# First stage: kernel tables built as products of short power tables, with 64-column matrix products

### Which function is being tuned?

```python
def _L0_tok_ref(C, log_dt, log_w_real, w_imag, L):       # H, N, L = 256, 64, 512
    dt = jnp.exp(log_dt)
    Cc = C[..., 0] + 1j * C[..., 1]
    w = -jnp.exp(log_w_real) + 1j * w_imag
    dtA = w * dt[:, None]
    K = dtA[:, :, None] * jnp.arange(L)
    Cm = Cc * (jnp.exp(dtA) - 1.0) / w
    K = jnp.einsum('chn,hnl->chl', Cm, jnp.exp(K))
    return 2 * K.real
h = _L0_tok_ref(x, ...)                                  # 8 x 256 x 512
h = _layernorm(h + _L0_attn_ref(h, ...), axis=-1)        # attention stage
h = _layernorm(h + _L0_ffn_ref(h, ...), axis=-1)         # 64 experts, 8 of them for each token
return h
```

### What was edited?

The positions of a kernel table become powers of a base: l = 64 * a + 8 * u + v, and three tables of 8 powers each (of exp(dtA), of its 8th and of its 64th power, the last multiplied by the coefficients) are made in the preamble by complex squarings and products on VectorE, after sines and exponentials of the bases alone. In a block, ScalarE copies the slices of the tables (five copies of 128 elements per partition), VectorE and GpSimd each form one of two products V of the two short tables, and VectorE and GpSimd form G as before, with A now cut out of a power table. A, Tr and the partial product G1 lie in PSUM. Both V parts accumulate into the same sum; a product of TensorE has 64 columns in place of 32, and there are 32 products per block, as before. The sums are written into hT by four instructions per block in place of one.

The diff, cut:

```diff
@@ -90,43 +90,44 @@
...
+        x, near = sb("x", [P, 2, 4, SEQ]), sb("near", [P, 2, 4, SEQ])
+        mags = sb("mags", [P, 3, SEQ])
+        base = sb("base", [P, 3, 3, 2, SEQ])
+        powers = sb("powers", [P, 3, 2, K, SEQ])
+        prod = sb("prod", [P, 4, 6, SEQ])
+        Ti = sb("Ti", [P, 2, HB, K])
+        flat = prod[:].rearrange("p k a h -> p (k a h)")
+        V = flat[:, 0:4 * HB * FINE].rearrange("p (t v h f) -> p t v h f", t=2, v=2, f=FINE)
+        G = flat[:, 4 * HB * FINE:].rearrange("p (t h a c) -> p t h a c", t=2, h=HB, c=BATCH)
         G2 = sb("G2", [P, 2, HB, COARSE, BATCH])
-        ps = ctx.enter_context(nc.psum_tensor("a_ps", [P, 2, HB, FCH, BATCH], F32))
+        ps = pb("ps", [P, 2, HB // 2, COARSE * BATCH])
+        slices = pb("slices", [P, 2, 512])
+        Tr = slices[:, :, 0:HB * K].rearrange("p t (h k) -> p t h k", k=K)
+        A = slices[:, :, HB * K:2 * HB * K].rearrange("p t (h k) -> p t h k", k=K)
+        G1 = pb("G1", [P, HB, COARSE, BATCH])
...
-                for i in range(SEQ // EB):
-                    hs = slice(i * EB, (i + 1) * EB)
-                    nc.gpsimd.tensor_tensor(EV[:, hs], bc(dr[:, hs], 2, FINE), bc(cst("count")[:, 0:FINE], 1, EB), ALU.mult).then_inc(exps_in, 1)
-
-                bt = G2[:].rearrange("p t h a c -> p (t h a c)").rearrange("p (s a) -> p s a", a=COARSE)
-                pool.wait_ge(dve_s, SCALED)
-                nc.gpsimd.tensor_tensor(B[:], tb, bc(qr, 2, COARSE), ALU.mult).then_inc(b_steps, 1)
-                nc.gpsimd.tensor_tensor(bt, ta, bc(qi, 2, COARSE), ALU.mult).then_inc(b_steps, 1)
-                pool.wait_ge(b_steps, 2)
-                nc.gpsimd.tensor_tensor(B[:], B[:], bt, ALU.subtract).then_inc(b_steps, 1)
-                pool.wait_ge(b_steps, 3)
+                nc.gpsimd.memset(powers[:, 0:2, 0, 0], 1.0).then_inc(ones, 1)
+                nc.gpsimd.memset(powers[:, 0:2, 1, 0], 0.0).then_inc(ones, 1)
                 pool.wait_ge(c_loaded, 64)
+                pool.wait_ge(ones, 2)
+                pool.wait_ge(act_s, HELD)
                 pool.wait_ge(dve_s, TABLES)
                 with nc.gpsimd.Fori(0, NB // 2) as i:
                     for par in range(2):
                         n = i * 2 + par
                         hs = bass.ds(n * HB, HB)
-                        pool.wait_ge(phased, n + 1)
-
-                        nc.gpsimd.tensor_tensor(tT[:, par], bc(di[:, hs], 2, FINE), bc(cst("count")[:, 0:FINE], 1, HB), ALU.mult).then_inc(angle, 1)
                         pool.wait_ge(g_ready, n + 1)
-                        nc.gpsimd.tensor_tensor(G2[:, par], bc(C[:, 1, hs], 2, COARSE), bc(B[:, hs], 3, BATCH), ALU.mult).then_inc(g2_ready, 1)
+                        by_k = lambda t, r: powers[:, t, r, :, hs].rearrange("p k h -> p h k")
+                        nc.gpsimd.tensor_tensor(G2[:, par], bc(C[:, 1, hs], 2, COARSE), bc(by_k(2, 1), 3, BATCH), ALU.mult).then_inc(g2_ready, 1)
+                        pool.wait_ge(products, n + 1)
+                        pool.wait_ge(sliced, n + 1)
+                        nc.gpsimd.tensor_tensor(V[:, par, 1].rearrange("p h (a b) -> p h a b", b=K), bc(Ti[:, par], 3, K),
+                                                bc(by_k(0, 1), 2, K), ALU.mult).then_inc(v2_ready, 1)
...
+                do(V_.tensor_scalar(half_turn, di, 0.5, None, ALU.mult), False)
+                do(V_.tensor_scalar(turn8, di, float(K), None, ALU.mult), False)
+                do(V_.tensor_scalar(turn64, di, float(FINE), None, ALU.mult))
+                do(V_.tensor_scalar(x[:, 1], x[:, 0], 0.25, None, ALU.add))
+                do(V_.tensor_scalar(near[:], x[:], ROUND, ROUND, ALU.add, ALU.subtract))
+                do(V_.tensor_tensor(near[:], near[:], x[:], ALU.subtract))
...
+                dve.wait_ge(act_s, BASES)
+                for r in range(2):
+                    do(V_.tensor_tensor(base[:, :, 0, r], x[:, 1 - r, 1:4], mags[:], ALU.mult), r == 1)
                 assert st.n == SCALED, st.n
-                do(V_.tensor_tensor(A[:], ta, bc(qr, 2, COARSE), ALU.mult), False)
-                do(V_.tensor_tensor(work, tb, bc(qi, 2, COARSE), ALU.mult))
-                do(V_.tensor_tensor(A[:], A[:], work, ALU.add))
+
+                def spread(k, n):
+                    return prod[:, k].rearrange("p a h -> p (a h)")[:, 0:n * SEQ].rearrange("p (a h) -> p a h", h=SEQ)
+
+                def square(to, of):
+                    re, im = base[:, :, of, 0], base[:, :, of, 1]
+                    do(V_.tensor_tensor(spread(0, 3), re, re, ALU.mult), False)
+                    do(V_.tensor_tensor(spread(1, 3), im, im, ALU.mult), False)
+                    do(V_.scalar_tensor_tensor(base[:, :, to, 1], re, 2.0, im, ALU.mult, ALU.mult))
+                    do(V_.tensor_tensor(base[:, :, to, 0], spread(0, 3), spread(1, 3), ALU.subtract))
+
+                def times(to, a, b, view):
+                    do(V_.tensor_tensor(view(0), a[0], b[0], ALU.mult), False)
+                    do(V_.tensor_tensor(view(1), a[1], b[1], ALU.mult), False)
+                    do(V_.tensor_tensor(view(2), a[0], b[1], ALU.mult), False)
+                    do(V_.tensor_tensor(view(3), a[1], b[0], ALU.mult))
+                    do(V_.tensor_tensor(to[0], view(0), view(1), ALU.subtract), False)
+                    do(V_.tensor_tensor(to[1], view(2), view(3), ALU.add))
...
+                square(1, 0)
+                square(2, 1)
+                assert st.n == POWERS, st.n
+                pair = lambda at: [base[:, 0:2, at, r] for r in range(2)]
+                cubes = [powers[:, 0:2, r, 3] for r in range(2)]
+                times(cubes, pair(0), pair(1), lambda k: spread(k, 2))
+                dve.wait_ge(act_s, COPIED)
+                for t in range(2):
+                    times([powers[:, t, r, 5:8] for r in range(2)], [powers[:, t, r, 1:4] for r in range(2)],
+                          [bc(base[:, t, 2, r], 1, 3) for r in range(2)], lambda k: spread(k, 3))
+                dve.wait_ge(act_s, HELD)
+                for at, n in enumerate((1, 2, 4)):
+                    times([powers[:, 2, r, n:2 * n] for r in range(2)], [powers[:, 2, r, 0:n] for r in range(2)],
+                          [bc(base[:, 2, at, r], 1, n) for r in range(2)], lambda k: spread(k, n))
                 assert st.n == TABLES, st.n
+                dve.sem_inc(g_ready, 2)
                 dve.wait_ge(c_loaded, 64)
-                V_.tensor_copy(tmp, tmp).then_inc(g_ready, 1)
-                V_.tensor_copy(tmpb, tmpb).then_inc(v_ready, 1)
-                dve.wait_ge(exps, SEQ // EB)
+                dve.wait_ge(ones, 2)
                 with V_.Fori(0, NB // 2) as i:
                     for par in range(2):
                         n = i * 2 + par
                         hs = bass.ds(n * HB, HB)
-                        dve.wait_ge(rounded, n + 1)
-                        V_.scalar_tensor_tensor(kk[:, par], kk[:, par], ROUND, t2[:, par], ALU.subtract, ALU.subtract).then_inc(residue, 1)
+                        dve.wait_ge(sliced, n + 1)
+                        dve.wait_ge(g_ready, n + 2)
+                        V_.tensor_tensor(G1[:], bc(A[:, par], 3, BATCH), bc(C[:, 0, hs], 2, COARSE), ALU.mult).then_inc(g1_ready, 1)
                         dve.wait_ge(products, n + 1)
-                        V_.tensor_tensor(G[:, par], bc(C[:, 0, hs], 2, COARSE), bc(A[:, hs], 3, BATCH), ALU.mult).then_inc(g1_free, 1)
-                        dve.wait_ge(g1_free, n + 1)
+                        V_.tensor_tensor(V[:, par, 0].rearrange("p h (a b) -> p h a b", b=K), bc(Tr[:, par], 3, K),
+                                         bc(powers[:, 0, 0, :, hs].rearrange("p k h -> p h k"), 2, K), ALU.mult).then_inc(v1_ready, 1)
+                        dve.wait_ge(g1_ready, n + 1)
                         dve.wait_ge(g2_ready, n + 1)
-                        V_.tensor_tensor(G[:, par], G[:, par], G2[:, par], ALU.add).then_inc(g_ready, 1)
-                        dve.wait_ge(sine, n + 1)
-                        V_.tensor_tensor(V[:, par], kk[:, par], EV[:, hs], ALU.mult).then_inc(v_ready, 1)
+                        V_.tensor_tensor(G[:, par], G1[:], G2[:, par], ALU.add).then_inc(g_ready, 1)
 
             @block.scalar
...
+                for m, times in enumerate((1, K, FINE)):
+                    do(A_.activation(mags[:, m], dr, ACT.Exp, scale=-float(times)))
...
+                def slice_of(n, par):
+                    hs = bass.ds(n * HB, HB)
+                    by_k = lambda half, t, r: powers[half, t, r, :, hs].rearrange("p k h -> p h k")
+                    A_.activation(A[:, par], by_k(slice(0, P), 2, 0), ACT.Copy)
+                    A_.activation(Tr[low, par], by_k(low, 1, 0), ACT.Copy)
+                    A_.activation(Tr[high, par], by_k(high, 1, 1), ACT.Copy)
+                    A_.activation(Ti[low, par], by_k(low, 1, 1), ACT.Copy)
```

(167 more changed lines are left out.)

### What does the profiler show before the change?

One profiled execution on the slowest core, in us unless ns is written; L12 is line 12 of the kernel. 1 busy time (PEld: TensorE's weight loads), 2 busy tenths in 40 slices (PEclk: granted clock), 3 DMA queues, 4 the chain that ended last, 5 costly groups with the idle time before them and its releaser, 6 DMA issues. The chain is left out here.

```text
span 1619.7 us, 30957 instructions
## 1 busy us (share of the span) xinstructions
PE 1217.7 (75%) x7398; PEld 854.5 (53%) x7399; DVE 984.1 (61%) x2092; ACT 698.8 (43%) x2002; POOL 730.1 (45%) x694
## 2 busy tenths in 40 slices
PE   0034456888888888875978635999999999999575
PEld 0034443565565565553645414777777777777122
DVE  7989932788688788873656541333333333333487
ACT  3344422677577677762222201333333333333233
POOL 7476623212213222101677745666666666666000
PEclk9995568899899999866999957999999999999788
DMA  4000018665565556602000105777778766775795
GB/s 97 0 1 0 0 69 156 126 108 103 99 114 111 104 106 128 105 1 70 27 23 23 20 7 178 255 270 263 242 259 273 258 230 227 262 258 205 315 407 218
DMA packets 81136, 231.48 MB, mean 143 GB/s; under 512 B 19280, under 2 KB 20177, under 8 KB 78738
## 3 DMA queue, kind: packets, MB, share of 16 engines
q1 hardware_dynamic: 50642, 152.55, 34.8%
q0 software_dynamic: 30400, 77.84, 14.2%
HBM read 245.68 MB, written 67.73 MB: 193 GB/s over the span
## 5 line engine op out<-in xcount | busy, mean ns | idle before, releaser
L1455 PE MATMUL d_pG<-d_W,d_XT 128*128 x1280 | 303.8, 380 | 0.0
L571 ACT ACTIVATE b_E<-b_pS,b_negmax 128x256 f32<-128x256 f32 x512 | 235.7, 474 | 134.5 <-DVE b_negmax L493 134.0
L1455 PEld LDWEIGHTS d_pG<-d_W,d_XT 128*128 128x128 f32 x1280 | 231.6, 191 | 25.0 <-issue 0.2
L1285 DVE SCALAR_TENSOR_TENSOR d_inter<-d_ex,d_pG 128x128 f32<-128x128 f32 x160 | 46.0, 287 | 309.6 <-ACT d_ex L1406 309.6
L493 DVE TENSOR_REDUCE b_negmax<-b_pS 128x2 f32<-128x512 f32 x256 | 172.4, 674 | 84.8 <-PE b_pS L640 81.3
L1324 POOL DMA_INDIRECT d_X<-h,d_sourcec x168 | 163.1, 971 | 118.4 <-DVE d_Y L1293 84.9
L1333 POOL DMA_INDIRECT choices<-d_Y,d_destc x160 | 162.7, 1017 | 58.6 <-issue 52.7
L312 PE MATMUL a_ps<-a_G,a_U 128*64 128x32 f32 x1024 | 58.1, 294 | 160.6 <-DVE a_U L244 127.5
L454 POOL TENSOR_TENSOR b_mul<-b_mul 128x256 f32<-128x256 f32 x32 | 23.2, 726 | 328.0 <-DVE b_mul L489 328.0
L1469 PE MATMUL d_pY<-d_W,d_interT 128*128 x320 | 164.6, 596 | 2.4 <-issue 1.8
L868 POOL DMA_INDIRECT lists<-c_entryc,c_pos x128 | 127.5, 996 | 64.1 <-issue 52.7
(11 more groups left out here) (256 smaller groups left out, 2272.1 us busy)
## 6 DMA issues: line engine op xcount, KB each, us to landing
d_W<-in_w_experts SPq DMA_DIRECT2D x160, 768.0 KB
b_qk<-qk_parts SPq DMA_DIRECT2D x256, 128.0 KB, 4.7
e_G<-choices SPq DMA_DIRECT2D x16, 2048.0 KB, 10.8
qk_parts<-b_split SPq DMA_DIRECT2D x32, 512.0 KB, 3.2
h<-y SPq DMA_DIRECT2D x16, 256.0 KB
out<-e_o SPq DMA_DIRECT2D x16, 256.0 KB, 9.7
d_X<-h,d_sourcec POOLq DMA_INDIRECT x168, 4.2
choices<-d_Y,d_destc POOLq DMA_INDIRECT x160, 3.9
```

What stands on the lines that cost most here:

```text
L571: ins = A_.activation(E[:, j % 2, g, s], pS[:, j % 2, g, s], ACT.Exp, bias=negmax[:, j % 2, g, s:s + 1], accum_out=sums[:, j % 2, g, s:s + 1])
L1455: ins = T_.matmul(pG[:, u % 2, 0:2 * INTER], XT[:, u % 2, j * P:(j + 1) * P], W[:, bass.ds(at, 1), j * 2 * INTER:(j + 1) * 2 * INTER].rear ...
```

### How fast was the old version?

| what | us |
|---|---|
| median of 3 runs (lowest to highest) | 1623.49 (1616.74 to 1636.58) |
| the profiled execution, its own time | 1621.63 |
| the profiled execution, its span | 1619.7 |
| TensorE's instruction of the first stage that came first, start | 95.04 |
| last write into hT, end | 219.28 |
| first instruction of VectorE in attention, start | 219.59 |

### Faster or slower?

The kernel now needs 4.6% less time.

The kernel after the change took 1551.49 us (1547.39 to 1557.65), against 1625.24 us before: a ratio of 0.9537, 95% interval 0.9499 to 0.9575. The profiled execution took 1557.65 us, with a span of 1555.8 us.

A forecast was written before the change was run, and what follows sets the result against it. The prediction took VectorE and GpSimd to set the pace of the first stage's blocks, with TensorE waiting. It summed 58 us from the blocks and 15 from the preamble to 73 us saved: 1551 us, range 1533 to 1592.

The forecast's parts named there:

- VectorE and GpSimd set the pace of the blocks: In the 16 blocks, TensorE waits for VectorE and GpSimd, and a block takes 8.0 us before the change.
- operands in PSUM would end most of their slowing: In the blocks, moving operands into PSUM lets 1024-element VectorE operations take 1.22 us, not 2.97 beside GpSimd.
- a block would take 4.4 us: First-stage blocks: 4.4 us each with waits, in place of 8.0; 16 x 3.6 = 58 us saved.
- the preamble's term: Preamble before the blocks: first products near 70 us in place of 95, 25 us saved, less some 10.
- the allowance for waits: In a block: VectorE needs 3.7 us and GpSimd 3.9; with waits the forecast took 4.4 us.
- the preamble would gain 15 us: Preamble: without long GpSimd work, about 75 short VectorE operations end near 62 us; 25 us saved, less some 10.
- The 10 us that were then taken off: Preamble: some 10 us deducted for waits on ScalarE and strided reads, which the prediction said it couldn't price.
- TensorE would keep up: In a block: 64 passes with 64 columns estimated at 3.63 us at full clock, up to 7 at half.
- the busier engine would hold the full clock: In the blocks: TensorE, being busier after the change, should stay at the full clock.
- the 7 us feared for half clock: In a block: TensorE's 64 passes with 64 columns could take up to 7 us at half clock.
- ScalarE's nine copies: In a block: nine short ScalarE copies estimated to come to about 3 us.
- the whole sum would reach the end: Attention starts when the first stage ends, so all of 58 + 15 = 73 us comes off the kernel time.

### Why was the prediction right in its sum and wrong in two of its terms?

The main cause of the gain is that VectorE and GpSimd no longer hold each other up. With nothing but the sliced tables and the partial product moved from PSUM back to SBUF, a block took 8.45 us in place of 4.68 (8.00 before the change), the first stage ended 60.0 us later, and the kernel took 1619.4 us in place of 1551.5, in a series in which the kernel before took 1630.3 in place of 1625.2. With eight GpSimd multiplications put back into the preamble, the stage ended 24.2 us later and the kernel took 1578.0 us. The two add up to 84 us, more than the 77.0 that the stage gained. By this estimate, which takes them as independent, the new tables and products alone would have made the stage about 7 us longer. What they did is argued rather than shown by a run: they left GpSimd next to nothing to do in the preamble, and gave each of VectorE's three operations in a block an operand in PSUM, where the kernel before, with two of its tiles moved there, kept one with both inputs in SBUF.

The Trainium skill, SBUF — State Buffer, section "SBUF: two separate sides", says that a GpSimd operation and a VectorE operation with two SBUF inputs, or in a mode that uses two ports, need the same shared pair of ports: whichever starts first locks it for its whole instruction, and the other is blocked meanwhile. These traces agree: with the operands in SBUF an addition that takes 1.2 us alone ended 1.09 us after GpSimd's instruction ended, and with one of the two inputs in PSUM it took 1.21 us beside GpSimd; with the operands in SBUF but GpSimd idle, it took 1.22.

Point by point:

- **That VectorE and GpSimd set the pace of the blocks, and that operands in PSUM would end most of their slowing: right.** The evidence ahead of time was a reduction with one input, a weaker case than a product of two. The kernel before, with two tiles moved to PSUM and the same operations, shows it for itself: its residue operation fell from 2.97 to 1.23 us and its stage by 26.2 us.
- **That a block would take 4.4 us, which saves 58 us: too short.** It took 4.68 us, which saved 15 x 3.32 = 49.8 us from the first product to the last. Two steps failed. One is the count: 16 blocks at 3.6 us make 58, but only 15 lie between the first products and the last, and the first block is already in the start of the first product, which the preamble's term counts; this is 3.6 us of the miss. The other, 15 x 0.28 = 4.2 us, is the price of 1.22 us for each VectorE operation and 1.95 for each GpSimd one, whose error the allowance for waits did not cover. The two products V read a table with a step of 256 elements: VectorE's took 2.24 us, GpSimd's 2.59, and each engine's sum came to 4.7 us. With VectorE's read made consecutive it took 1.21 us, and with GpSimd's made consecutive instead, that took 1.95. The prediction named stepped reads, but took them off in the preamble, where the table products ran at 1.22 us per 1024 elements.
- **That the preamble would gain 15 us, 25 less 10 for waits and strided reads: too little.** It gained 27.6 us. VectorE's work ended at 60.8 us, where 62 was worked out from element counts, and the first product came at 67.4, where 70 was worked out. The 10 us that were then taken off stood on no row, and the first product came earlier than the sum without them.
- **That TensorE would keep up: right, but not for the reason given.** The forecast was 3.63 us per block at the full clock, up to 7 at half, and that the busier engine would hold the full clock. It did not: the granted clock moved between both levels (0.78 of full on average from 71.5 to 141.5 us). Nor was the 3.63 us a price at the full clock: the block that it was read from, at 215 us in the kernel before, ran at a granted clock of 0.50. TensorE kept up because the 64 passes with 64 columns took 2.08 us at the full clock and 3.63 near half (0.53), both less than a block. At the 7 us feared for half clock it would have set the pace; that it didn't is luck. ScalarE's nine copies took 3.6 us a block where 3 were estimated, and did not set the pace.
- **That the whole sum would reach the end: right in the medians, not in the pair of profiles.** The stage ended 77.0 us earlier and the median fell by 73.8. The profiled spans differ by only 63.9 us: the profiled execution after the change was the slowest of its four (1557.65 us), and attention in it, from its first VectorE instruction to the first positions of the expert lists, took 569.4 us against 558.5 before. With the operands in SBUF the same attention code took 556.9 us, with the GpSimd multiplications back in the preamble 557.9, and in the kernel before with two tiles in PSUM 568.6, so the change is not what lengthens it. What does stays open.

The misses were 8 us too much in the blocks and 12.6 us too little in the preamble; they made up for most of each other, so that a sum of 73 us stood against 77.0 at the end of the stage. The mechanism was forecast; that the sum came so close is luck.

### What carries over to other kernels?

Where VectorE's time for the same operation doubles beside GpSimd, look at how many of its inputs lie in SBUF before counting operations: with the operands back in SBUF, 60.0 of the 77.0 us that the stage had gained were gone here. A VectorE that is busy for 99% of a stretch may be waiting inside its instructions, which the number of instructions in that stretch shows (7 in 20 us, against 29 after the change). And take a long GpSimd operation out of a chain of short VectorE ones, since most of the short ones then take nearly as long as a GpSimd instruction (3.7 us in place of 0.42 for 256 elements).

### What did the runs show that was not expected?

The windows of single blocks, of the kernel before (first two lines) and of the kernel after, each with the 64 passes of one block. The columns are the stretch and its length, the busy us of PE, weight load, VectorE, ScalarE and GpSimd, the granted clock, DMA share and GB/s:

```profile
95.00:99.00 4.00, 3.63 (x64) 3.50 (x64) 4.00 (x2) 1.25 (x2) 4.00 (x2) 1.00 0.01 2
127.00:131.00 4.00, 3.51 (x64) 3.50 (x64) 4.00 (x3) 0.83 (x1) 4.00 (x2) 0.50 0.00 0
```

```profile
81.30:83.50 2.20, 2.08 (x64) 1.95 (x64) 2.08 (x2) 2.13 (x7) 2.20 (x2) 1.00 0.00 0
128.20:131.90 3.70, 3.63 (x64) 3.49 (x64) 3.58 (x3) 1.96 (x5) 3.70 (x3) 0.53 0.00 0
```

The second window ends 0.1 us before its block, whose 64 passes take 3.63 us. Passes with 64 columns cost no more than those with 32: 3.63 us per block at the lower level (1.2 GHz), where the weight loads beside them are busy for 3.49 us. At the full clock (2.4 GHz) the 64-column blocks took 2.08 us, but the 32-column blocks of the kernel before took 3.63 even where full clock was granted. Why those did not profit is not shown by any run.

GpSimd pays for a stepped read as well: 1.95 us became 2.51 when it alone stepped, 2.59 when VectorE's product stepped beside it. The Trainium skill, GPSIMD Engine Reference, section "Performance pitfalls for Q7 kernels", gives about 50% more per element, in kernels for GpSimd's cores, for a read with a step of over 8 bytes; the 29 to 33% measured here, with one of two inputs stepped, go the same way and less far.
